# Layer 0, batch 0: the keys' parts and stacks through ScalarE's transfer queue, the queries' through SyncE's

## The chip, the cores and the metric

One Trainium2 chip; the kernel runs on one core. The metric is device time in microseconds (us). The engines are called PE (TensorE), DVE (VectorE), ACT (ScalarE), POOL (GpSimd) and SP (SyncE). SP computes nothing here: it waits on semaphores and issues transfers (DMAs). "SPq" and "ACTq" in a row of the profile are the queues of instructions of those engines.

## The reference

Two layers of adaptive conditioning, attention and a routed feed-forward network work on x of 2 batches x 512 tokens x 128 features. The change touches only the very first stage, the attention of layer 0:

```python
y = jnp.einsum('bnh,boh->bno', x, W) + b[:, None, :]
qkv = y @ w_qkv.T
q, k, v = jnp.split(qkv, 3, axis=-1)
q, k, v = (to_heads(q), to_heads(k), to_heads(v))     # 16 heads of 8
q = q * cos + rotate_half(q) * sin
k = k * cos + rotate_half(k) * sin
attn = jnp.einsum('bhqd,bhkd->bhqk', q, k) / math.sqrt(hd)
attn = jax.nn.softmax(attn, axis=-1)
out = jnp.einsum('bhqk,bhkd->bhqd', attn, v)
```

All four products of queries and keys must be near float32. The kernel gets this from bfloat16 products: each of q and k is split into three bfloat16 parts whose sum is the float32 value, and one product over 72 rows (3 x 3 parts x 8 features) gives all pairs of parts.

## The kernel before

**Parts.** For batch b the kernel numbers queries n = 2b and keys n = 2b + 1. PE computes the projections (L470) and the values (L476); DVE rotates a tensor in three operations (L1059, L1060, L1062). Then the parts are made in turns between ACT and DVE: ACT copies the rotated tensor to bfloat16 (the first part, L1549, semaphore `part_a`), DVE subtracts it (L1043, `res_a`), ACT copies the rest (the second part, L1552, `part_b`), DVE subtracts again (L1047, the third part, `part_c`). Last in each batch ACT copies the values V out of PSUM (L1555, `vaug_ready`). ACT goes through batch 0 and then batch 1 in this order, and the next thing it does is the first exponential (L1639).

**Stacks.** The 72 rows of a head lie across partitions in another order than PE leaves them, so each part goes out to a buffer in DRAM (`parts_layer0`, function `send_parts`, DMA at L336) and comes back as a stack of 72 partitions (function `fetch_stack`, DMA at L345) into QS (queries) and KS (keys). Queries are sent in 3 transfers, keys in 5, since keys are read back in three shifted windows; each transfer has 128 KB. A fetch takes 3 transfers of 24 partitions each. The stacks of batch 0 are fetched in two portions: heads 0 to 3 (3 x 96 KB for queries and as much for keys, semaphore `heads_0`) and heads 4 to 15 (3 x 288 KB for each, `heads_1`). A fetch waits until all sends of its tensor have landed (`parts_out_0` for the queries of batch 0, `parts_out_1` for its keys). All of this is issued by SP, in the order of its program: the 8 sends of batch 0, the 4 groups of fetches, the 8 sends of batch 1, then `neg_rows(0)`, the stacks of batch 1 (`heads_2`, 6 transfers of 384 KB), and `neg_rows(1)`. The functions `send` and `fetch` go through both tensors of a batch.

**Maxima.** PE's `s_max(m)` (L491) computes scores for the row maxima, one product for each of 4 heads x 4 query tiles of a group; DVE reduces each from PSUM (L1073) over three banks in turn, so PE waits for DVE from the fourth product on (`smax_done`). The first product of all waits for `heads_0`, for all rotations, and for the value copies of both batches:

```python
if u == 0 and g in (0, 1, NG):
    pe.wait_ge(S["heads_in"][min(g, 2)], STACK_IN)
if m == 0:
    pe.wait_ge(S["rot_cos"], 8)
    pe.wait_ge(S["vaug_ready"], B)
```

Product 16 begins the second group and waits for `heads_1`. After product 17 stands `neg_t(0)` (L502), which turns the 16 maxima of the first group; DVE copies them (L1080), POOL splits them into three parts (L1831 to L1834, `neg_split`), and SP's `neg_rows(0)` sends them as three more rows of QS (L371, 3 transfers). The scores proper (`scores`, L511) wait for these rows; ACT takes the exponentials (L1639), and PE multiplies them with V (L521). From there on the products for maxima run 28 products ahead of the scores. `neg_rows(1)` does the same for the second group; in SP's program it stands behind the stacks of batch 1.

The change touches `send(0, ...)` and `fetch(0, ...)` in SP's program and ACT's loop over the two batches at L1546 to L1556.

Of the kernel before, what the change touches and what calls it, by code (L numbers as in the profile page):

```python
# [34 lines left out]
B, T = 2, 512  # L35
NT = T // P
H, HD = 16, 8
GH = 4
NG = H // GH
G = B * NG  # L40
PARTS = 3
# [70 lines left out]
def build(nc, a, out):  # L112
    ctx = ExitStack()
    with ctx:
        def sb(name, shape, dt=F32):
            return ctx.enter_context(nc.sbuf_tensor(name, shape, dt))

        S = {}
# [23 lines left out]
        KS = sb("KS", [P, B, H * LW], BF16)  # L142
# [71 lines left out]
        parts = early[:, 0:PW].bitcast(BF16).rearrange("p (n i t) -> p n i t", n=4, i=PARTS)  # L214
# [12 lines left out]
        for n in range(4):  # L227
            k, words = n % 2, PARTS * LW // 2
            buf, at = ((room, (0, 2 * words, 2 * words + 2 * LW)), (early, (6400 - 2 * LW - 2 * words, None, 6400 - 2 * LW)))[n // 2]
# [44 lines left out]
        parts_dram = [nc.dram_tensor(f"parts_layer{n}", [4, WINDOW, HD, H, width], BF16, kind="Internal").ap()  # L274
                      for n, width in enumerate((T, LW))]
# [12 lines left out]
        parts_out = lambda n, layer: 16 * (PARTS if n % 2 == 0 else WINDOW) * (layer + 1)  # L288
        STACK_IN = 16 * STACK_DMAS
        landmark_stacks = lambda b, g: STACK_IN * (b + (2 if g < NG - 1 else 1))  # L290
        first_count = lambda g, it: FIRST_PRODUCTS.index((g, 2 * it + 1)) + 1
        second_count = lambda g, it: SECOND_PRODUCTS.index((g, 2 * it + 2)) + 1
        wn_count = lambda g, it: sum(step < 2 * ITERS for _, step in SECOND_PRODUCTS[:second_count(g, it - 1)])
        SHRINK = 4.0 / 13.0
        LARGE = SHRINK ** -ITERS
# [4 lines left out]
        def _(sp):  # L300
# [30 lines left out]
            def send_parts(n, layer, i, src):  # L331

                sp.wait_ge(S[("part_a", "part_b", ("part_c", "l1_parts")[layer])[i]], (n + 1) if i == 2 else 4 * layer + n + 1)
                dram = parts_dram[layer]
                for w in range(i, PARTS if n % 2 == 0 else WINDOW, PARTS):
                    sp.dma_start(dram[n, w].rearrange("d h t -> (d h) t"), src[:, i, 0:dram.shape[-1]]  # L336
                                 ).then_inc(S["parts_out"][n], 16)

            def fetch_stack(n, dram, layer, heads, done):
                b, width = n // 2, dram.shape[-1]  # L340
                sp.wait_ge(S["parts_out"][n], parts_out(n, layer))
                R = PARTS * HD
                for k in range(PARTS):
                    w = 0 if n % 2 == 0 else k
                    sp.dma_start((QS if n % 2 == 0 else KS)[k * R:(k + 1) * R, b, heads.start * width:heads.stop * width],  # L345
                                 dram[n, w:w + PARTS, :, heads].rearrange("i d h t -> (i d) h t").rearrange("r h t -> r (h t)")
                                 ).then_inc(done, 16)

            sp.wait_ge(S["ones_rows"], 1)
            def send(b, layer, src):  # L350
                for i in range(PARTS):
                    for n in (2 * b, 2 * b + 1):
                        send_parts(n, layer, i, src[n])

            def fetch(b, layer, heads, done):
                for n in (2 * b, 2 * b + 1):
                    fetch_stack(n, parts_dram[layer], layer, heads, done)


            parts0 = [parts[:, n] for n in range(4)]  # L360
            send(0, 0, parts0)
            fetch(0, 0, slice(0, GH), S["heads_in"][0])
            fetch(0, 0, slice(GH, H), S["heads_in"][1])
            send(1, 0, parts0)
            def neg_rows(g):

# [1167 lines left out]
        def _(act):  # L1534
            f = nc.scalar.activation


            act.wait_ge(S["ld_in"], 48)
            for b in range(B):
                if b == 1:  # L1540
# [5 lines left out]
            for b in range(B):  # L1546
                for n in (2 * b, 2 * b + 1):
                    act.wait_ge(S["rot_done"], n + 1)
                    f(parts[:, n, 0, 0:T], qk[:, n % 2, 0:T], ACT.Copy).then_inc(S["part_a"], 1)  # L1549
                for n in (2 * b, 2 * b + 1):  # L1550
                    act.wait_ge(S["res_a"], n + 1)
                    f(parts[:, n, 1, 0:T], res[:, n % 2, 0:T], ACT.Copy).then_inc(S["part_b"], 1)  # L1552
                act.wait_ge(S["const_ready"], 2)
                act.wait_ge(S["v_ps"], b + 1)
                f(V[:, b, :, :, 0:HD], ps[:, (5 * b + 4) % 8, :].rearrange("p (n h d) -> p n h d", n=NT, h=H),  # L1555
                  ACT.Copy).then_inc(S["vaug_ready"], 1)  # L1556


            def copy_out(b, bk):
# [73 lines left out]
            for n in range(G * UN + UN):  # L1633
                g, k, u = n // UN, n // GH, n % UN
# [335 lines left out]
```

## Time and profile before

| | us |
|---|---|
| median of 3 runs | 493.36 |
| the three runs | 493.36, 485.19, 494.69 |
| the profiled execution | 492.47 |
| its span | 490.7 |
| PE busy | 423.5 (86% of the span) |
| DVE busy | 292.6 (60%) |
| ACT busy | 234.0 (48%) |
| POOL busy | 111.0 (23%) |

The rows further down are read like this. A timeline row gives start, length, engine, line, operation, output <- input, the number of instructions merged, and in brackets the idle time before it and what ended it. A row of waits gives who waited for whom, the total, the number and the longest. A row of windows gives a stretch, and in it the busy time of each engine, the clock granted to PE (1.00 is 2.4 GHz, 0.50 is 1.2 GHz), the busy share of the 16 DMA engines and what they moved. The length of an SP row is the time in which the transfer was issued; when it landed is told apart.

### The profile page before, as it was taken

Reading aid. Unit: us, or ns where it says so; the run is one execution under the profiler, and the core shown is the slowest. Engines: PE = TensorE matmul, PEld = TensorE weight load, DVE = VectorE, ACT = ScalarE, POOL = GpSimd, SP = SyncE. Lnnn points to the kernel's source line nnn. Section 1 sums busy time; section 2 is a strip of 40 time slices with the busy share of each in tenths; the row PEclk is TensorE's granted clock in tenths of the full one; section 3 lists DMA queues with packets and bytes.
Section 4 is the critical chain, followed back from the end, with each engine's and each line's share of the span. In section 5 each row is a group of like instructions: output and inputs, shape, how many; then the busy total and the mean of one; then the engine's idle time right before and its main releaser. Section 6 shows DMA issues by size and latency. Waiting matters only on the chain.

```text
span 490.7 us, 7551 instructions
## 1 busy us (share of the span) xinstructions
PE 423.5 (86%) x2675; PEld 245.4 (50%) x2675; DVE 292.6 (60%) x666; ACT 234.0 (48%) x445; POOL 111.0 (23%) x137
## 2 busy tenths in 40 slices
PE   2958979999888898889793987899999999688896
PEld 1411223333322465364451645799889977562544
DVE  1789758887843364655774680466256544854562
ACT  1320647776767635635652554354464345531240
POOL 7201101111120100001542121366146425221000
PEclk9965789999989999999888698899999999997999
DMA  6274725300003000173158100000000000000000
GB/s 181 89 183 132 159 56 108 65 2 2 3 1 61 0 1 1 66 196 90 48 171 177 34 4 3 1 1 0 2 2 1 1 0 1 1 1 0 1 21 22
DMA packets 28242, 23.17 MB, mean 47 GB/s; under 512 B 14214, under 2 KB 25886, under 8 KB 27918
## 3 DMA queue, kind: packets, MB, share of 16 engines
q1 hardware_dynamic: 28206, 22.70, 18.4%
q8 instruction: 21, 0.34, 0.3%
q14 instruction: 15, 0.12, 0.1%
HBM read 17.23 MB, written 5.24 MB: 46 GB/s over the span
## 4 chain that ended last, share of the span: by engine, by line
PE 60%; DVE 12%; ACT 5%; issue 5%; SPq 3%; DMA 2%; POOL 0%; DVEq 0%; ACTq 0%
PE ps L947 8%; PE ps L955 7%; PE ps L521 6%; PE ps L511 5%; PE ps L653 3%; PE ps L491 3%; DMA QS<-negT 2%; PE ps L935 2%; PE ps L829 2%; PE ps L639 2%; PE ps L740 2%; PE ps L882 2%; ACT PT L1639 2%; SPq L345 1%; PE ps L918 1%
## 5 line engine op out<-in xcount | busy, mean ns | idle before, releaser
L1639 ACT ACTIVATE PT<-ps 128x512 f32<-128x512 f32 x128 | 70.0, 602 | 55.8 <-PE ps L511 55.7
L1073 DVE TENSOR_REDUCE negm<-ps 128x1 f32<-128x512 f32 x128 | 81.2, 682 | 21.9 <-PE ps L491 21.7
L491 PE MATMUL ps<-KS,QS 72*128 72x512 bf16 x128 | 57.2, 455 | 7.9 <-DMA KS<-parts_layer 7.7
L1902 POOL TENSOR_TENSOR late<-late 128x544 f32<-128x544 f32 (+1 forms) x36 | 41.8, 1160 | 72.2 <-ACT late L1764 72.1
L947 PE MATMUL ps<-late 128*128 128x136 f32 x384 | 54.3, 286 | 0.9 <-DVE late L1473 0.8
L511 PE MATMUL ps<-QS,KS 75*128 75x512 bf16 x128 | 50.2, 407 | 4.7 <-DMA QS<-negT 3.0
L947 PEld LDWEIGHTS ps<-late 128*128 128x128 f32 x384 | 49.8, 195 | 3.8 <-DVE late L1473 3.4
L1764 ACT ACTIVATE late<-ps 128x544 f32<-128x544 f32 x48 | 29.9, 623 | 43.5 <-PE ps L947 43.5
L1462 DVE SCALAR_TENSOR_TENSOR late<-ps,late 128x544 f32<-128x544 f32 (+1 forms) x36 | 22.8, 636 | 34.8 <-ACT late L1764 34.6
L955 PE MATMUL ps<-late 128*128 128x136 f32 (+1 forms) x288 | 39.3, 277 | 3.3 <-DVE late L1462 3.2
L955 PEld LDWEIGHTS ps<-late 128*128 128x128 f32 x288 | 36.7, 190 | 6.6 <-DVE late L1462 5.2
L521 PE MATMUL ps<-PT,V 128*16 128x512 f32 x256 | 36.5, 643 | 2.7 <-ACT PT L1639 2.0
L511 PEld LDWEIGHTS ps<-QS,KS 75*128 75x128 bf16 x128 | 12.6, 101 | 45.9 <-ACT PT L1639 28.5
L1831 POOL CAST negT<-negR 16x128 bf16<-16x128 f32 (+1 forms) x16 | 4.5, 282 | 108.4 <-issue 69.5
L491 PEld LDWEIGHTS ps<-KS,QS 72*128 72x128 bf16 x128 | 13.2, 104 | 31.1 <-DVE negm L1073 15.1
L1270 DVE TENSOR_REDUCE negm<-ps 128x4 f32<-128x512 f32 x32 | 21.8, 682 | 11.4 <-PE ps L706 11.4
L1699 ACT ACTIVATE PT<-ps 128x512 f32<-128x512 f32 x32 | 18.2, 595 | 15.8 <-PE ps L727 15.6
L1866 POOL TENSOR_TENSOR early<-featT,rsum 128x512 f32<-128x512 f32 x8 | 8.3, 1039 | 74.1 <-DVE rsum L1284 74.1
L1473 DVE SCALAR_TENSOR_TENSOR late<-ps,late 128x544 f32<-128x544 f32 x30 | 21.5, 717 | 3.1 <-PE ps L955 3.0
L1268 DVE TENSOR_REDUCE negm<-ps 128x1 f32<-128x512 f32 x32 | 21.7, 679 | 1.0 <-PE ps L703 1.0
L1737 ACT ACTIVATE PT<-ps 128x512 f32<-128x512 f32 x32 | 19.0, 593 | 3.7 <-PE ps L873 3.7
L727 PE MATMUL ps<-QS,KS 75*128 75x128 bf16 x128 | 13.1, 231 | 8.3 <-DMA QS<-negT 7.3
(246 smaller groups left out, 716.1 us busy)
## 6 DMA issues: line engine op xcount, KB each, us to landing
QS<-parts_layer SPq DMA_DIRECT2D x24, 120.0 KB
KS<-parts_layer SPq DMA_DIRECT2D x24, 120.0 KB
parts_layer<-early SPq DMA_DIRECT2D x16, 128.0 KB, 2.8
parts_layer<-QS SPq DMA_DIRECT2D x8, 160.0 KB, 1.8
parts_layer<-early SPq DMA_DIRECT2D x8, 160.0 KB, 1.9
QS<-parts_layer SPq DMA_DIRECT2D x3, 384.0 KB
KS<-parts_layer SPq DMA_DIRECT2D x3, 384.0 KB
QS<-parts_layer SPq DMA_DIRECT2D x3, 288.0 KB
```

The source lines that it names most:

```text
L491: mm(bank(m % 3), QS0[b][0:PROD, h, tile(u % NT)], KS0[b][0:PROD, h, :], start=True, stop=True).then_inc(S["smax_ps"], 1)
L511: mm(bank(3 + n % 3), KS0[b][0:KROWS, h, tile(kb)], QS0[b][0:KROWS, h, :], start=True, stop=True).then_inc(S["st_ps"], 1)
L521: r = mm(ps[32 * j:32 * j + VW, 6, :], V[:, b, kb, g % NG * GH + j, :], PT[:, kb % 2 * 4 + j, :], start=(kb == 0), stop=(kb == NT - 1))
L947: r = mm(head_ps(l, j, 0, WA), Wl[l][:, j, 0:P], Wl[l][:, j, :], start=True, stop=True)
L955: r = mm(head_ps(l, j, at, w), W2l[l][:, j, 0:P], Dl[l][:, j, at:at + w], start=True, stop=True)
L1073: v.tensor_reduce(negm[:, g % 2, u:u + 1], bank(m % 3), AX.X, ALU.max, negate=True).then_inc(S["smax_done"], 1)
L1268: r = v.tensor_reduce(negm[:, g % 2, c + 4:c + 5], src, AX.X, ALU.max, negate=True)
L1270: r = v.tensor_reduce(negm[:, g % 2, c:c + 4], src.rearrange("p (n m) -> p n m", n=NT), AX.X, ALU.max, negate=True)
L1462: v.scalar_tensor_tensor(out=Dl[l][:, :, at:WA], in0=lane_ps[l][:, :, at:WA], scalar=-1.0 / (7 * scale_of(it)), in1=Wl[l][:, :, at:WA], op ...
L1639: f(PT[:, k % 2 * 4 + n % GH, :], bank(3 + n % 3), ACT.Exp, scale=MAPS).then_inc(S["exp_done"], 1)
L1764: f(W2l[g % LANES], lane_ps[g % LANES], ACT.Copy, scale=15.0 / (13 * scale_of(it))).then_inc(S["w2_ready"], 1)
L1902: g_.tensor_tensor(Fl[l][:, :, at:WA], Wl[l][:, :, at:WA], W2l[l][:, :, at:WA], ALU.subtract).then_inc(S["f_ready"], 1)
```

## The change

The queries' 3 sends and 6 fetches of batch 0 stay with SP. The keys' 5 sends and 6 fetches leave SP's program; a new function `first_keys`, called in ACT's program between batch 0 and batch 1, issues them on ACT's transfer queue. It waits first for the parts, then for the landing of all five sends, and issues the stacks; ACT goes on to batch 1 only behind it. Batch 1 and layer 1 are as they were, and so is what is transferred.

```diff
             parts0 = [parts[:, n] for n in range(4)]
-            send(0, 0, parts0)
-            fetch(0, 0, slice(0, GH), S["heads_in"][0])
-            fetch(0, 0, slice(GH, H), S["heads_in"][1])
+            for i in range(PARTS):
+                send_parts(0, 0, i, parts0[0])
+            fetch_stack(0, parts_dram[0], 0, slice(0, GH), S["heads_in"][0])
+            fetch_stack(0, parts_dram[0], 0, slice(GH, H), S["heads_in"][1])
             send(1, 0, parts0)
...
+            def first_keys():
+                dram, R = parts_dram[0][1], PARTS * HD
+                act.wait_ge(S["part_b"], 2)
+                for w in (0, 3, 1, 4):
+                    nc.scalar.dma_start(dram[w].rearrange("d h t -> (d h) t"), parts[:, 1, w % PARTS, 0:T]
+                                        ).then_inc(S["parts_out"][1], 16)
+                act.wait_ge(S["part_c"], 2)
+                nc.scalar.dma_start(dram[2].rearrange("d h t -> (d h) t"), parts[:, 1, 2, 0:T]).then_inc(S["parts_out"][1], 16)
+                act.wait_ge(S["parts_out"][1], parts_out(1, 0))
+                act.wait_ge(S["ones_rows"], 1)
+                for at, (lo, hi) in enumerate(((0, GH), (GH, H))):
+                    for k in range(PARTS):
+                        nc.scalar.dma_start(KS[k * R:(k + 1) * R, 0, lo * T:hi * T],
+                                            dram[k:k + PARTS, :, lo:hi].rearrange("i d h t -> (i d) h t").rearrange("r h t -> r (h t)")
+                                            ).then_inc(S["heads_in"][at], 16)
...
                 f(V[:, b, :, :, 0:HD], ps[:, (5 * b + 4) % 8, :].rearrange("p (n h d) -> p n h d", n=NT, h=H),
                   ACT.Copy).then_inc(S["vaug_ready"], 1)
+                if b == 0:
+                    first_keys()
```

On ACT, at the program's start, the program before has this (early holds the rotated tensors and their parts, PT the exponentials; a name in brackets is the semaphore waited for):

```order
L1549 ACTIVATE early<-early 128x512 [waits rot_done] x2
L1552 ACTIVATE early<-early 128x512 [waits res_a] x2
L1555 ACTIVATE V<-ps 128x64x8 [waits v_ps,const_ready]
L1549 ACTIVATE early<-early 128x512 [waits rot_done] x2
L1552 ACTIVATE early<-early 128x512 [waits res_a] x2
L1555 ACTIVATE V<-ps 128x64x8 [waits v_ps,const_ready]
L1639 ACTIVATE PT<-ps 128x512 [waits st_ps] x8
```

And the changed program, in which L1566 is the old L1549, L1569 the old L1552, L1572 the old L1555 and L1658 the old L1639:

```order
L1566 ACTIVATE early<-early 128x512 [waits rot_done] x2
L1569 ACTIVATE early<-early 128x512 [waits res_a] x2
L1572 ACTIVATE V<-ps 128x64x8 [waits v_ps,const_ready]
L1543 DMA parts_layer<-early 128x512 [waits part_b]
L1543 DMA parts_layer<-early 128x512 x3
L1546 DMA parts_layer<-early 128x512 [waits part_c]
L1551 DMA KS<-parts_layer 24x2048 [waits ones_rows,parts_out_1]
L1551 DMA KS<-parts_layer 24x2048 x2
L1551 DMA KS<-parts_layer 24x6144 x3
L1566 ACTIVATE early<-early 128x512 [waits rot_done] x2
L1569 ACTIVATE early<-early 128x512 [waits res_a] x2
L1572 ACTIVATE V<-ps 128x64x8 [waits v_ps,const_ready]
```

Eleven transfers, one of them behind a wait for transfers, now stand ahead of the part copies and the value copy of batch 1.

On SP, from the first send on, the program before has this (L336 with early is a send, L345 a fetch, L371 a transfer of maxima):

```order
L336 DMA parts_layer<-early 128x512 [waits part_a,ones_rows]
L336 DMA parts_layer<-early 128x512 [waits part_a]
L336 DMA parts_layer<-early 128x512
L336 DMA parts_layer<-early 128x512 [waits part_b] x2
L336 DMA parts_layer<-early 128x512
L336 DMA parts_layer<-early 128x512 [waits part_c] x2
L345 DMA QS<-parts_layer 24x2048 [waits parts_out_0]
L345 DMA QS<-parts_layer 24x2048 x2
L345 DMA KS<-parts_layer 24x2048 [waits parts_out_1]
L345 DMA KS<-parts_layer 24x2048 x2
L345 DMA QS<-parts_layer 24x6144 [waits parts_out_0]
L345 DMA QS<-parts_layer 24x6144 x2
```

And the changed program, down to the first transfer of maxima (now L372):

```order
L336 DMA parts_layer<-early 128x512 [waits part_a,ones_rows]
L336 DMA parts_layer<-early 128x512 [waits part_b]
L336 DMA parts_layer<-early 128x512 [waits part_c]
L345 DMA QS<-parts_layer 24x2048 [waits parts_out_0]
L345 DMA QS<-parts_layer 24x2048 x2
L345 DMA QS<-parts_layer 24x6144 [waits parts_out_0]
L345 DMA QS<-parts_layer 24x6144 x2
L336 DMA parts_layer<-early 128x512 [waits part_a] x2
L336 DMA parts_layer<-early 128x512
L336 DMA parts_layer<-early 128x512 [waits part_b] x2
L336 DMA parts_layer<-early 128x512
L336 DMA parts_layer<-early 128x512 [waits part_c] x2
```

The sends of batch 1 now stand right behind the queries' stacks, in a queue that the keys' stacks are no longer in.

## Rows read from the trace of the kernel before

**Rows 1.** The page's shares of the chain that ended last, by engine and line
```profile
PE 60%; DVE 12%; ACT 5%; issue 5%; SPq 3%; DMA 2%; POOL 0%; DVEq 0%; ACTq 0%
```

**Rows 2.** The waits from 15 to 70 us: engine, waited for, total, times, longest
```profile
PE ps L491 <- DMA KS<-parts_layer: 7.7, 2, 6.2
...
PE ps L511 <- DMA QS<-negT: 3.0, 1, 3.0
```

**Rows 3.** The timeline of SP from 16 to 62 us
```profile
19.67 3.78 SPq L336 DMA_DIRECT2D parts_layer<-early  x8
24.37 1.13 SPq L345 DMA_DIRECT2D QS<-parts_layer  x3
25.54 1.17 SPq L345 DMA_DIRECT2D KS<-parts_layer  x3
...
27.98 1.40 SPq L345 DMA_DIRECT2D KS<-parts_layer  x3
29.43 4.01 SPq L336 DMA_DIRECT2D parts_layer<-early  x8
43.98 1.89 SPq L371 DMA_DIRECT2D QS<-negT  x3
45.91 1.74 SPq L345 DMA_DIRECT2D QS<-parts_layer  x3
```

**Rows 4.** The timeline of ACT from 18 to 30 us
```profile
18.97 1.18 ACT L1549 ACTIVATE early<-early 128x512 bf16<-128x512 f32 x2
...
21.49 0.58 ACT L1555 ACTIVATE V<-ps 128x512 f32<-128x512 f32 x1
24.27 0.63 ACT L1549 ACTIVATE early<-early 128x512 bf16<-128x512 f32 x1 [2.20 <-DVE early L1062]
...
28.29 0.58 ACT L1555 ACTIVATE V<-ps 128x512 f32<-128x512 f32 x1
```

**Rows 5.** The timeline of all engines from 0 to 60 us: PE's first products, DVE's reductions
```profile
21.02 1.29 DVE L1047 TENSOR_TENSOR early<-early 128x512 bf16<-128x512 f32 x2
...
29.94 9.23 PE L491 MATMUL ps<-KS,QS 72*128 72x512 bf16 x16 [6.22 <-DMA KS<-parts_layer]
...
30.63 9.66 DVE L1073 TENSOR_REDUCE negm<-ps 128x1 f32<-128x512 f32 x16 [1.00 <-PE ps L491]
...
40.65 1.03 PE L491 MATMUL ps<-KS,QS 72*128 72x512 bf16 x2 [1.48 <-DMA KS<-parts_layer]
...
41.47 0.42 PE L502 MATMUL ps<-ident,negm 128*16 128x128 f32 x1
```

**Rows 6.** Line L336, from 18 to 24 us and then from 29 to 34 us: durations, landings
```profile
L336 SPq DMA_DIRECT2D parts_layer<-early x8: 319/445/457, 19.7 to 23.0; - x8
...
DMA to landing us min/median/max: 1.7/1.8/1.9
...
DMA to landing us min/median/max: 3.8/10.4/10.7
```

**Rows 7.** Windows: stretch, us, busy PE, PEld, DVE, ACT, POOL, clock, DMA share, GB/s
```profile
24.00:27.00 3.00, 0.00 (x0) 0.00 (x0) 2.81 (x5) 1.26 (x3) 0.00 (x0) 1.00 0.53 167
27.00:29.90 2.90, 0.00 (x0) 0.00 (x0) 2.28 (x7) 1.72 (x4) 0.00 (x0) 0.50 0.81 188
29.90:40.60 10.70, 9.22 (x16) 1.64 (x16) 9.66 (x16) 0.00 (x0) 0.00 (x0) 0.50 0.80 190
40.60:42.30 1.70, 1.65 (x5) 0.52 (x5) 1.01 (x3) 0.00 (x0) 0.00 (x0) 0.50 0.75 260
42.30:43.90 1.60, 1.48 (x4) 0.21 (x2) 1.60 (x3) 0.00 (x0) 1.33 (x4) 0.50 0.04 13
47.00:54.00 7.00, 7.00 (x22) 1.90 (x21) 5.84 (x9) 3.58 (x6) 0.00 (x0) 0.50 0.79 174
54.00:57.00 3.00, 3.00 (x21) 0.92 (x17) 1.89 (x4) 2.10 (x4) 0.73 (x3) 0.95 0.77 169
```

**Rows 8.** The chain that ended last, its first long piece (start us, us, what)
```profile
59.71 4.50 DMA QS<-negT
```

## The prediction

> **What bounds the kernel now.** I read the page's chain first: PE holds 60% of it and DMA only 2% [rows 1]. That says that transfers matter in few places, and that a gain must come from one of those. Second, the waits of the stretch in which the moved transfers run: PE stands 7.7 us behind `KS<-parts_layer` in two waits, the longer 6.2 us, and 3.0 us behind `QS<-negT` [rows 2]. Third, the timelines, to see how the places hang together [rows 3 to 5]. SP issues the 8 sends of batch 0 from 19.67, the queries' first stack at 24.37, the keys' at 25.54, and the last large fetch ends at 29.38. PE's first product for maxima starts at 29.94, released by the keys' stack. DVE then reduces 16 scores in 9.66 us, 0.60 each, to 40.29, and PE has nothing until product 16 gets `heads_1` at 40.65. Only then comes `neg_t(0)`, at 41.47. Fourth, the windows: PE is idle from 24.0 to 29.9 and the clock is already down to 0.50 by 27 [rows 7].
>
> The waits for data are therefore a series: start of the products, `heads_1`, `neg_t(0)`, the maxima's rows through POOL, SP's issue at 43.98, the stacks of batch 1 behind it at 45.91, and `neg_rows(1)`, which lands at 64.21 and is the first piece of the last chain [rows 3, 5, 8]. What moves `neg_t(0)` moves SP's issue at 43.98, by that the 6 fetches of batch 1 that stand behind it, and by both the landing at 64.21; the rest of the program follows one for one. So the sum is made at `neg_t(0)`, 41.47.
>
> **What the change takes away.** Five sends and six fetches leave SP. The eight sends took 3.78 us in issue, 0.45 each [rows 3, 6]. The queries' third part is ready with ACT's and DVE's work and not with SP's: today its send is the seventh of eight and starts near 22.5; three alone wait only for their parts, and the third part of the queries is the first of the two DVE operations (L1047) that take 1.29 us from 21.02, so it goes out near 21.7 [rows 5]. With 1.8 us to land [rows 6], the queries' stack can be issued at 23.6 in place of 24.37, 0.8 us sooner; its large fetch, behind it, ends its issue at about 26.0. By itself this buys nothing, since PE needs the keys too.
>
> **What it adds on ACT.** `first_keys` begins when V's copy of batch 0 is done, at 22.07 (21.49 + 0.58) [rows 4]. No row shows a transfer issued by ACT. Bounds from SP's: 0.32 us to 0.58 us each, since the shortest of L336 is 0.319 and a third of the 1.74 us row is 0.58; I take 0.45 for a send and 0.43 for a fetch (1.17 and 1.40 us for three) [rows 3, 6].
> - Sends: four from 22.1, the fifth at 23.9. It needs `part_c`, there by 22.4.
> - Landing: 1.8 us in the first eight, 3.8 to 10.7 for those of batch 1, which are sent while stacks are under way [rows 6]. Here the queries' stacks begin at 23.6 beside the last send, so it is a little above the first value: I take 2.2. All keys' parts have landed at 26.1.
> - Six fetches: 2.57 us, to 28.7. The keys' first stack is issued at 26.1 in place of 25.54, the large one ends at 28.7 in place of 29.38.
> - Batch 1 on ACT. Its first copy ran at 24.27; it now starts at 28.7. With nothing missing, the same five operations of batch 0 took from 18.97 to 22.07, 3.10 us, in turns with DVE [rows 4]. V of batch 1 is copied at 31.8; before it was at 28.87.
>
> PE's first product needs both value copies and `heads_0`. `heads_0` was at 29.94, 3.2 us behind the end of its issue at 26.71 [rows 3, 5]; now that issue ends at 27.3, so at 30.5, or at up to 31.5 as the queries' 864 KB stand ahead in the other queue. The value copy is later than either. The wait that goes (SP's issue) is so replaced by one for ACT: start at 31.8, **1.9 us later**.
>
> Covered by what? The 16 reductions then end at 42.15 in place of 40.29. But before, PE and DVE stood until `heads_1` at 40.65, and `neg_t(0)` came 0.82 behind it. If `heads_1` is there in time, products 16 and 17 slip in beside the reductions, and `neg_t(0)` follows the sixteenth at once, at 42.2: only **0.7 us later** than 41.47. About 1.2 of the 1.9 us is paid from the old idle time.
>
> **When does heads_1 land?** From 24.0 to 42.3 the DMA engines moved 3 x 167 + 2.9 x 188 + 10.7 x 190 + 1.7 x 260 = 3521 KB, then stopped (13 GB/s) [rows 7]. That is the stacks (576 + 1728 KB) and the 8 sends of batch 1 (1024 KB), 3328 KB, and the tail of the first sends. So the work is one body that ends at 42.3, and `heads_1` came out at 40.6 since in one queue the keys stood ahead of the sends, whose landing took 10.4 us in the median [rows 6]. Now the sends stand in the other queue, behind the queries alone, and go on beside the keys' large stack: `heads_1` moves towards the end of the body. The body begins up to 0.8 us sooner. Ends: 39.9 (the keys keep their place and gain the 0.7 us) and 42.3 (the keys come last and nothing is gained). I take 41.5; then `neg_t(0)` is at 42.4, **+0.9**. I round the sum to +1.0.
>
> The Trainium skill, "DMA: Bandwidth & Descriptors", section "Queues, rings and completion order", says that each DMA engine goes round robin between the queue rows that have work. By that rule `heads_1` would lie at the upper end and the sum would be +1.6; the trace has just one queue at work and can't show it.
>
> SP's sends of batch 1 wait for ACT's copies: parts at 29.3 to 32.1 in place of 24.9 to 29.1, issue until about 33 in place of 33.44. Nothing is late by that.
>
> After `neg_t(0)` the shift is carried whole. The clock rose between 54 and 57, about 24 us after the products began [rows 7]. If its rise moves by 1.9 and the work by 1.0, then 0.9 us more runs at 0.50, where PE did 22 products in 7.00 us against 21 in 3.00: 0.5 us more, and PE's 3.0 us wait for `neg_rows(1)` [rows 2] covers most of it.
>
> **Sum.** 492.47 + 1.0 = 493.5 by the profiled execution. It lies 0.9 below the median of 493.36, so by the median it would be 494.4. I give 494.0. Bounds of the forecast's own mechanism: with ACT's issues at 0.32 and a landing of 1.7, sends to 23.7, landed at 25.1, fetches to 27.0, value copy at 30.1, reductions to 40.5: -0.9. With 0.58 and a landing of 3.8: fifth send at 24.4, landed at 28.2, fetches to 31.7, value copy at 34.8, start +4.9, less 1.2: +3.7. So 491.6 to 496.2 on the profiled time.
>
> **The rivals.**
> 1. *Two queues fill the DMA engines better.* For it: their share is only 0.53 from 24 to 27 and 0.80 up to 40.6, at 190 GB/s, where 260 GB/s was reached just after [rows 7]. Then `heads_0` and `heads_1` land early, and only the chain through ACT is left. It can't go below its fastest form: -0.9, thus 491.6, or 492.5 by the median. Against: the fetches are the slow part, not their issue (2.57 us of issue, 12 us of drain). The Trainium skill, same page, section "Issuing engines are not separate DMA queues", states that a second issuing engine saves only the issuing time; with that alone the sum would be the forecast's +1.0.
> 2. *ACT's wait for its own sends grows long* (slower). The fifth send shares the DMA engines with the queries' stacks of 1152 KB, issued from 23.6 to 26.0. If it lands like those of batch 1, 10.4 us after its issue [rows 6], ACT is released at 34.3, ends its fetches at 36.9, and V is copied at 40.0: the products begin 10.1 late, less 1.2 is +8.9, 501.4. It decides from a landing over 3.8 us on. Against: the stacks come behind four of the five sends, and the first eight landed within 1.9.
> 3. *No difference.* ACT's delay is just what PE and DVE idled: +0, 492.5 to 493.4. It needs issues of 0.35 us and `heads_1` by 40.6.
> 4. *The clock.* PE's idle time grows from 5.9 to 7.8 us. The clock was down at 27 in either case; if it now comes back several us later than the work does, as much work as PE did in 3.00 us from 54 to 57 takes 7.00 as from 47 to 54 [rows 7]: 4 us more, of which the 3.0 us wait for `neg_rows(1)` hides little once it is used up by the shift. +4 on the forecast's +1.0 gives 497.5.
>
> **How the numbers follow.** Forecast (+0.3 to +3.7) 0.55; rival 1 0.15; rival 2 0.08, of which only its far end reaches 2%; rival 3 0.15; rival 4 0.07. 2% of 493 is 9.9 us, about what a measurement of this kernel can tell from no change, for the three runs lie 9.5 us apart. No case but rival 2 comes near it: slower by over 2% 0.03, faster by over 2% 0.02 (a median that falls in runs like the 485.19 and a gain together), within 2% 0.95. The bounds give 491.6 to 497.5; the runs' spread is the larger part, since one of three lay 8 us below the others: low 487. High 498: the forecast's upper bound by the median, 497.1, and rival 4's 497.5 with a little over.
>
> **What would show it.** Right: V's second copy ends near 31.8 and the first product starts with it; SP's queries' stack at 23.6; ACT idle about 2 us for its sends; `neg_t(0)` at 42.0 to 43.2; product 16 waits under 1 us; landing of `neg_rows(1)` near 65.2; profiled time 493 to 494. Wrong: the first product released by the keys' stack and not by V; `heads_1` before 39.9, which would mean that two queues carry more; a landing of the fifth send over 3.8 us; a time that moved by more than `neg_t(0)` did, which would point to the clock.

## The result and the profile after

The changed kernel is slower. Its first four runs have a median of 497.37 us (494.88 to 501.7), four runs of the kernel before 492.05; the ratio is 1.0207, 95% interval [1.0151, 1.0263]. Measured again beside the kernel before (e5: 12 runs against 29) it is 494.19 against 490.35, ratio 1.0080 [1.0012, 1.0149]. A median is over all runs of a kernel and a ratio compares only its fast ones, so the two need not agree. Single runs of one kernel lie up to 17 us apart, and one run of the kernel before (beside e1 to e4) took 554.76, at a mean granted clock of 0.724. Both intervals lie above 1, so the changed kernel is slower; they only just miss each other, so the size is open: the estimates go from 4 to 10 us. The forecast was 1 us.

The profiled execution took 497.81 us (span 495.9). The same views as before, of the changed kernel. First SP's timeline:

```profile
18.34 2.69 SPq L336 DMA_DIRECT2D parts_layer<-early  x3
22.45 2.38 SPq L345 DMA_DIRECT2D QS<-parts_layer  x6
29.54 3.81 SPq L336 DMA_DIRECT2D parts_layer<-early  x8
48.70 1.89 SPq L372 DMA_DIRECT2D QS<-negT  x3
50.64 1.35 SPq L345 DMA_DIRECT2D QS<-parts_layer  x3
```

ACT's timeline (L1566 is the old L1549, L1572 the old L1555):

```profile
20.66 0.58 ACT L1572 ACTIVATE V<-ps 128x512 f32<-128x512 f32 x1
20.78 1.83 ACTq L1543 DMA_DIRECT2D parts_layer<-early  x4
22.65 0.47 ACTq L1546 DMA_DIRECT2D parts_layer<-early  x1
26.19 2.64 ACTq L1551 DMA_DIRECT2D KS<-parts_layer  x6
28.88 1.15 ACT L1566 ACTIVATE early<-early 128x512 bf16<-128x512 f32 x2 [7.64 <-issue]
30.27 1.23 ACT L1569 ACTIVATE early<-early 128x512 bf16<-128x512 f32 x2 [0.24 <-DVE early L1044]
31.41 0.58 ACT L1572 ACTIVATE V<-ps 128x512 f32<-128x512 f32 x1
```

The timeline of all engines: PE's first products and `neg_t(0)`:

```profile
35.80 10.42 PE L492 MATMUL ps<-KS,QS 72*128 72x512 bf16 x18 [13.41 <-DMA KS<-parts_layer]
...
46.21 0.38 PE L503 MATMUL ps<-ident,negm 128*16 128x128 f32 x1
```

These answer to [rows 3 to 5]. ACT did what it should, within about 1 us: the keys' stacks were issued at 26.19, V of batch 1 was copied by 31.99. But PE did not start then. It stood 13.41 us, released at 35.80 by `KS<-parts_layer`: the keys' first stack came 9.6 us after its issue, where before it was 4.4 us (25.54 to 29.94). From there the 18 products run through without a wait for `heads_1`, and `neg_t(0)` is at 46.21 in place of 41.47. The scores then start at 52.16 in place of 47.45.

Each execution reaches this stage a little sooner or later (here 0.83 us sooner; PE's first eight projection products took 5.41 us in place of 6.65), so below I count from the end of V's first copy, 22.07 before and 21.24 after:

| | first product | `neg_t(0)` |
|---|---|---|
| before | +7.9 | +19.4 |
| changed | +14.6 | +25.0 |
| changed, again (e5) | +14.8 | +25.2 |

In this pair of executions the shift is handed on as foretold. From the chain that ended last, the piece that answers to [rows 8]:

```profile
64.18 5.78 DMA QS<-negT
...
70.00 0.39 PE ps L512
```

`neg_rows(1)` lands at 69.96 in place of 64.21, and the span is 5.2 us longer.

Why was the stack late? The view of the DMA queues tells SP's queue (q1) from ACT's (q10; it carried 1.84 MB, the keys' 5 sends and 6 fetches). For the changed kernel, 26 to 30 us, then 30 to 32, then 32 to 36 (packets, MB, share of 16 engines):

```profile
q1 hardware_dynamic: 73, 0.61, 73.6%
...
q1 hardware_dynamic: 133, 0.22, 43.9%
q10 hardware_dynamic: 46, 0.15, 35.9%
...
q10 hardware_dynamic: 117, 0.68, 81.4%
q1 hardware_dynamic: 184, 0.18, 13.5%
```

Though the keys' stacks were issued from 26.19 on, nothing moved on ACT's queue until 30. All that moved was SP's queue: the queries' large stack of 864 KB, whose issue had ended at 24.83. Then the picture turns round, and ACT's queue has the DMA engines. The queues took turns in blocks of microseconds, here. The trace's records of single packets put it more sharply: the queries' large stack is 72 rows of 12 KB, moved from 25.24 to 32.89, and the first row of the keys' first stack starts at 30.87, 4.7 us after its issue.

### The profile page after: what moved, and what is told of

It is laid out like the page before. It is cut to its first block, busy times and chain, and to the rows that moved or that the text cites. A ratio compares the mean times of both kernels' runs of the same rounds, so it can differ in the third digit from the quotient of the medians.

```text
span 495.9 us, 7552 instructions
## 1 busy us (share of the span) xinstructions
PE 425.5 (86%) x2675; PEld 246.3 (50%) x2675; DVE 292.7 (59%) x666; ACT 234.3 (47%) x445; POOL 111.1 (22%) x137
## 3 DMA queue, kind: packets, MB, share of 16 engines
q10 hardware_dynamic: 936, 1.84, 1.5%
## 4 chain that ended last, share of the span: by engine, by line
PE 60%; DVE 11%; ACT 5%; issue 5%; SPq 2%; DMA 2%; POOL 0%; DVEq 0%; ACTq 0%
PE ps L948 8%; PE ps L956 8%; PE ps L522 6%; PE ps L512 4%; PE ps L654 3%; PE ps L492 3%; DMA QS<-negT 2%; PE ps L936 2%; PE ps L830 2%; PE ps L640 2%; PE ps L741 2%; PE ps L883 2%; PE ps L919 2%; SPq L345 2%; ACT PT L1658 1%
## 5 line engine op out<-in xcount | busy, mean ns | idle before, releaser
L1658 ACT ACTIVATE PT<-ps 128x512 f32<-128x512 f32 x128 | 70.2, 601 | 56.6 <-PE ps L512 56.4
```

What stands on the lines that cost most here:

```text
L1658: f(PT[:, k % 2 * 4 + n % GH, :], bank(3 + n % 3), ACT.Exp, scale=MAPS).then_inc(S["exp_done"], 1)
```

## The experiments

In all texts below, theory T says that the order of issue costs: the queries' large stack went out ahead of the keys' first one. Theory A says that ACT, blocked by its own wait, costs. Theory C says that it is the clock that falls in PE's longer idle time.

**e1: hold the queries' large stack.** In the changed kernel:

```diff
+            sp.wait_ge(S["heads_in"][0], STACK_IN)
             fetch_stack(0, parts_dram[0], 0, slice(GH, H), S["heads_in"][1])
```

> The changed kernel, but SP issues the queries' large stack only when heads_0 is full, so nothing large is in the DMA engines ahead of the keys' first stack. Theory T (order: the keys' first stack came at 35.8 since the queries' 864 KB had been issued 1.4 us before it): heads_0 lands by 30.5, PE's first product starts with V's second copy at about 32.0, neg_t(0) at 42 to 43 in place of 46.2, and the time is 3 to 4.5 us under the changed kernel's. Theory A (ACT's blocked queue is what costs): the first product stays where it was or moves by less than 1 us, and the time stays at that of the changed kernel.

One wait more, and the first product starts with V's copy. The timeline of e1:

```profile
30.68 0.58 ACT L1573 ACTIVATE V<-ps 128x512 f32<-128x512 f32 x1
...
31.40 10.41 PE L493 MATMUL ps<-KS,QS 72*128 72x512 bf16 x18 [8.46 <-ACT V L1573]
...
41.80 0.38 PE L504 MATMUL ps<-ident,negm 128*16 128x128 f32 x1
```

The releaser is now `ACT V`, and the first product is at +10.1, `neg_t(0)` at +20.5: 1.1 us later than before, and 4.5 us sooner than in the changed kernel. From 26 to 30 us its queue view reads

```profile
q10 hardware_dynamic: 146, 0.66, 61.6%
q1 hardware_dynamic: 2, 0.00, 0.0%
```

The first row of the keys' first stack moves at 26.50, 0.9 us after its issue at 25.56. T holds. The median of e1 was 491.79 in 4 runs from 482.52 to 498.23, too few and too wide to tell a time; e6 repeats it.

**e2: only the five sends on ACT.** `first_keys` without its waits for the landing and without its fetches; SP fetches all stacks as before.

> Only the five sends of the keys' parts are on ACT's queue; all stacks are fetched by SP in the order of the kernel before. T: the keys' first stack is issued behind the queries' first one alone, at 25.5 to 26.5, and lands near 30; ACT is free for batch 1 at 23; first product at 29.5 to 30.5, time within 1 us of the kernel before. A rival, that a send on ACT's queue lands late beside SP's transfers (3.5 us for the fifth in the changed kernel): the stack is issued at 26.5 or later and the time is 1 to 2 us over the kernel before.

The timelines of SP and PE in e2:

```profile
22.17 1.16 SPq L345 DMA_DIRECT2D QS<-parts_layer  x3
25.59 1.11 SPq L345 DMA_DIRECT2D KS<-parts_layer  x3
```

```profile
29.47 9.22 PE L492 MATMUL ps<-KS,QS 72*128 72x512 bf16 x16 [7.14 <-DMA KS<-parts_layer]
```

The first product is at +8.5, `neg_t(0)` at +19.9, against +7.9 and +19.4; 489.03 us in 10 runs against 489.19 in 19, ratio 1.0003 [0.9954, 1.0053]. The sends on a second queue cost nothing here and buy nothing: the queries' stack goes out 1.1 us sooner than before by this count, yet the keys' parts land only 3.2 us after their last send was issued at 22.37, and the keys' stack is what PE waits for.

**e3: the order alone, in one queue.** In the kernel before, nothing on ACT:

```diff
-            fetch(0, 0, slice(0, GH), S["heads_in"][0])
-            fetch(0, 0, slice(GH, H), S["heads_in"][1])
+            for n in (0, 1):
+                fetch_stack(n, parts_dram[0], 0, slice(0, GH), S["heads_in"][0])
+                fetch_stack(n, parts_dram[0], 0, slice(GH, H), S["heads_in"][1])
```

> The kernel before, with nothing on ACT's queue; SP only fetches both stacks of the queries ahead of both of the keys. T: the keys' first stack lands behind the queries' large one, at 34 to 36; first product then, neg_t(0) at 45 to 46.5, time like the changed kernel's (4 to 6 us over the kernel before). Theory A or a cost of a second queue: ACT is untouched and there is one queue, so the time stays within 1.5 us of the kernel before.

The timeline of e3:

```profile
25.59 2.42 SPq L345 DMA_DIRECT2D KS<-parts_layer  x6
...
34.51 10.42 PE L492 MATMUL ps<-KS,QS 72*128 72x512 bf16 x18 [12.76 <-DMA KS<-parts_layer]
```

The first product is at +13.6 and `neg_t(0)` at +24.0: 4.6 of the changed kernel's 5.6 us, with ACT untouched and one queue. The stack takes 8.9 us from its issue. 492.84 us in 10 runs, ratio 1.0084 [1.0042, 1.0127], 3.7 us over the kernel before by the medians where 4 to 6 were expected, and as much as e5 finds for the changed kernel. So what the second queue did was mainly to change the order.

**e4: only the fetches on ACT.** `first_keys` without its sends; SP sends all parts as before.

> Only the keys' fetches are on ACT's queue; SP does all eight sends as before. The keys' first stack is issued near 25.5, at the same time as the queries' large stack on SP. T in its strict form (what is issued first keeps the DMA engines): it lands at 30 to 36 according to which is issued first, and DMA work on ACT's queue is small until SP's queue has drained. A: ACT is released for batch 1 at about 28, V's second copy ends at 31.3, the first product starts there, time 1 to 2 us over the kernel before.

SP began its six fetches at 23.97 and ACT its six at 24.44, side by side. The timeline of PE, and the queues from 26 to 30 us:

```profile
33.30 10.42 PE L491 MATMUL ps<-KS,QS 72*128 72x512 bf16 x18 [9.98 <-DMA KS<-parts_layer]
```

```profile
q1 hardware_dynamic: 163, 0.50, 54.8%
q10 hardware_dynamic: 80, 0.23, 26.6%
```

Issued side by side, both queues move, ACT's with less than a third of the bytes. The rows of the keys' first stack go from 25.77 to 31.38, and from 27.20 on rows of the queries' large one move among them. First product +11.6, `neg_t(0)` +22.0, 492.38 us in 4 runs, ratio 1.0137 [1.0045, 1.0229]. ACT's copy of V was ready at 30.41, 2.9 us before the stack; here too the stack decided, and the strict form of T (one queue at a time) fell. Of these two traces, the second queue had no share only in the one where the other's large transfer was well ahead (first row 1 us before the keys' issue, against 2.8 us behind it in e4).

**e5 and e6: the changed kernel and e1 again, for the times.**

> The changed kernel again, beside the kernel before and e6 on one chip, for the size of the loss. If the loss is the keys' first stack alone (theory T), neg_t(0) stands 5 to 6 us later than in the kernel before (counted from the end of V's first copy) and the time is 5 to 8 us over it.

> The kernel of e1 again for its time: its trace has neg_t(0) only 1.1 us later than before, counted from the end of V's first copy. T: 4 to 6 us under e5 and 0 to 2 us over the kernel before. If most of the loss were elsewhere, it would stay within 2 us of e5.

e5: 494.19 us, 3.8 over the kernel before, less than the 5 to 8 expected; its timeline has

```profile
36.30 10.42 PE L492 MATMUL ps<-KS,QS 72*128 72x512 bf16 x18 [13.98 <-DMA KS<-parts_layer]
```

thus the first product at +14.8, and `neg_t(0)` at +25.2. e6: 491.17 us in 12 runs, ratio 1.0031 [0.9978, 1.0084], by the medians 3.0 under e5, where 4 to 6 were expected, and 0.8 over the kernel before. The intervals of e5 and e6 overlap: the times alone don't tell the two kernels apart, and that the wait gives the loss back is shown by the traces. The trace of e6 is less good than e1's:

```profile
31.85 9.22 PE L493 MATMUL ps<-KS,QS 72*128 72x512 bf16 x16 [9.28 <-ACT V L1573]
42.69 1.03 PE L493 MATMUL ps<-KS,QS 72*128 72x512 bf16 x2 [1.62 <-DMA QS<-parts_layer]
```

The first product is again released by V, at +10.9, but now the queries' large stack, held back, comes last: product 16 waits 1.62 us for it and `neg_t(0)` is at +22.6. So holding it gives 2.6 to 4.7 us of the delay of `neg_t(0)` back, and not always all of it.

**e7 to e10: the clock.** In PE's idle time before the first product, products that nobody reads are put in, 13 and 6 of them in the kernel before (e7, e9), 27 and 15 in the changed one (e8, e10):

```diff
+                if m == 0:
+                    pe.wait_ge(S["rot_cos"], 4)
+                    for _ in range(6):
+                        mm(bank(2), wqk[:, 0, :], y0T[:, 1, :], start=True, stop=True)
```

> The kernel before, with 13 float32 products of 128x512 (0.43 us each, 5.6 us, into a PSUM bank that nobody reads) in PE's idle time before the first product for maxima; the output is the same. Theory C (the clock that falls in PE's idle time costs time): the granted clock stays at 1.00 over 27 to 40 or at least rises earlier than 54, the scores from 47 on run at 0.22 to 0.27 us, and the time falls by up to 3 us. Rival: PE waits for DVE and then for neg_rows(1) all the same, so the time stays within 1 us.

> The changed kernel with 27 such products (11.6 us) in the same place, where PE idles 13.4 us. C: the low clock from 24 to 65 us goes or shortens, neg_t(1) and all behind it come up to 3 us earlier, time 2 to 4 us under e5. Rival: neg_t(0) stays at the keys' first stack plus 10.4 us, and neg_rows(1) is set by the stacks of batch 1 behind it: gain below 1.5 us.

Both expectations were built on 0.43 us for a product. The trace counts two matrix instructions for each, 0.86 us, so the fill ran over the gap: the first product came at +12.7 in e7 and +24.1 in e8, and the times were 492.85 (ratio 1.0089 [1.0050, 1.0129]) and 504.18. They test a delay, not the clock, but one thing is seen in e7's windows (the fields are those of [rows 7]):

```profile
24.00:34.00 10.00, 10.00 (x25) 4.30 (x24) 4.26 (x11) 2.35 (x4) 0.00 (x0) 1.00 0.76 186
34.00:39.00 5.00, 3.33 (x10) 0.76 (x8) 4.72 (x8) 0.00 (x0) 0.00 (x0) 1.00 0.74 164
39.00:47.00 8.00, 7.56 (x15) 1.36 (x14) 8.00 (x15) 0.00 (x0) 1.39 (x4) 0.51 0.27 91
```

With no idle gap at all, PE's clock is 1.00 to 39 and then falls to 0.50 all the same, after 5 us in which PE, waiting for DVE, was busy 3.33 of 5.00.

> The kernel before with 6 float32 products in PE's idle time: e7 showed that one takes 0.86 us and not 0.43, so that 13 of them ran over the gap and put the first product off by 4 us. 6 take 5.2 us and end before the stack is in. Theory C: the clock stays up longer, the time falls by 1 to 3 us. Rival, from e7, where the clock fell at about 39 all the same while PE worked at DVE's pace: the first product and neg_t(0) stay where they were (8 and 19.4 us behind the end of V's first copy), and the time stays within 1.5 us of the kernel before.

> The changed kernel with 15 such products, 12.9 us in a gap of 13.4 to 14. C: the low stretch of 41 us shortens and the time falls by 2 to 4 us under e5. Rival: neg_t(0) stays 25 to 26 us behind the end of V's first copy, the landing of neg_rows(1) follows it, and the gain is below 1.5 us.

e9: fill from 22.12 to 27.44, first product +8.8, `neg_t(0)` +20.4; 491.19 us in 10 runs, ratio 1.0085 [1.0011, 1.0159]. The low stretch did begin later: the clock from 27 to 35 is 0.77, where it was 0.50. No gain; rather a loss of 2 us, of which 1.0 stands in `neg_t(0)` of this one trace. e10: the fill ends as the first product begins at 34.59, +13.6; `neg_t(0)` is at 44.8, +23.8, so the stack was in by then, a little sooner than in e5. The time is 495.69 in 4 runs, ratio 1.0269 [1.0112, 1.0425]; e5's ratio, beside other runs of the kernel before, is 1.0080, so there is no gain here either. e10's windows:

```profile
27.00:35.00 8.00, 8.00 (x21) 3.39 (x20) 2.88 (x8) 2.87 (x5) 0.00 (x0) 1.00 0.84 199
...
54.00:65.00 11.00, 10.67 (x50) 2.67 (x48) 8.21 (x15) 6.92 (x13) 1.40 (x4) 0.83 0.76 161
```

Against the changed kernel's, where PE idled and then ran slowly throughout:

```profile
54.00:65.00 11.00, 11.00 (x35) 2.53 (x34) 6.51 (x11) 5.06 (x9) 1.39 (x4) 0.50 0.78 160
```

50 products in place of 35 in this stretch, and still no shorter time. Theory C as the cause of the loss finds no support. It isn't excluded for a part of it, since the fill has a cost of its own: e9 is slower than the kernel before.

**e11 and e12: hold the sends of batch 1.** The forecast said that these sends take DMA time from the keys' large stack. e11 is the kernel before, e12 is e2, each with

```diff
+            sp.wait_ge(S["heads_in"][1], STACK_IN)
             send(1, 0, parts0)
```

> The kernel before, but SP sends batch 1's parts only when heads_1 is full. If those sends take DMA time from the keys' large stack, heads_1 comes by 38, product 16 does not wait, and neg_t(0) stands 18.3 to 18.6 us behind the end of V's first copy in place of 19.4: 1 us gained, time 0 to 1.5 us under the kernel before. Rival: the sends stand behind the stack in the queue and take nothing; product 16 waits as before, and the stacks of batch 1 come later: no gain or a loss of 1 to 3 us.

> e2 (the keys' five sends on ACT, all stacks on SP in the old order) with the sends of batch 1 held as in e11, as a version that might beat both. Expected: neg_t(0) 18.5 to 19 us behind the end of V's first copy; time 0 to 2 us under the kernel before. Rival as for e11.

In e11 the sends went out at 40.03, and PE's timeline reads

```profile
29.14 9.23 PE L492 MATMUL ps<-KS,QS 72*128 72x512 bf16 x16 [5.83 <-DMA KS<-parts_layer]
40.06 1.03 PE L492 MATMUL ps<-KS,QS 72*128 72x512 bf16 x2 [1.69 <-DMA KS<-parts_layer]
```

`heads_1` comes at the same time with the sends out of the way, 18.4 us behind V's first copy against 18.6. In its window from 24 to 40 us

```profile
24.00:40.00 16.00, 9.22 (x16) 1.64 (x16) 14.44 (x27) 2.83 (x5) 0.00 (x0) 0.58 0.62 148
```

the stacks alone move 148 GB/s at a DMA share of 0.62. In the kernel before the same window has 182 GB/s at 0.75: the sends use DMA time that the stacks do not. The rival holds, for sends that stand behind the stacks in one queue. The times are 492.41 (ratio 1.0114 [0.9981, 1.0248], which decides nothing) and 492.07 (1.0147 [1.0059, 1.0235], slower), where up to 2 us of gain was expected. Neither beats the kernel before, nor does any version that was run.

## Why the prediction was wrong

- **What bounds the stage.** Right: a series from the first product over `neg_t(0)` to `neg_rows(1)`, and what moves `neg_t(0)` moves the landing. In the raw times of the two profiled executions `neg_t(0)` moved by 4.7, the landing of `neg_rows(1)` by 5.8, the span by 5.2. That "the rest of the program follows one for one" is not borne out beyond this pair: e5 has `neg_t(0)` as late, and a span of 488.8, shorter than the 490.7 before.
- **What the change takes away.** Right. The queries' stacks went out 1.2 us behind V's first copy (22.45 against 21.24); 1.5 was foretold.
- **What ACT pays.** Right in kind, and nearly in size: sends of 0.46 us and fetches of 0.44 against 0.45 and 0.43 assumed. The keys' stack was issued at 26.19 against 26.1, and V's second copy ended at 31.99 against 31.8, but this near only because the stage began 0.83 us sooner: behind V's first copy they are at +5.0 and +10.8 against +4.0 and +9.7. The term that was off is the landing of the fifth send, 3.5 us after its issue, where 2.2 was taken, within the bound of 3.8.
- **The step that failed.** "`heads_0` was at 29.94, 3.2 us behind the end of its issue at 26.71 [rows 3, 5]; now that issue ends at 27.3, so at 30.5, or at up to 31.5 as the queries' 864 KB stand ahead in the other queue. The value copy is later than either." It was at 35.8, so the value copy (31.99) was not the later one. The 864 KB were seen and priced at 1 us, from no row. e3 prices the same order in one queue at 5.7 us of the first product, e1 takes it away and brings back the forecast's own form of the start, with `ACT V` as the releaser and `neg_t(0)` at +1.1 against +0.9 forecast. The price could be worked out from the rows that were at hand: at 190 GB/s [rows 7] 864 KB (of 1024 bytes) are 4.7 us. That was not done.
- **heads_1.** Foretold at 41.5, from the idea that the sends of batch 1, now in the other queue, go on beside the keys' large stack and push it towards the end of the DMA work. In the changed kernel product 16 did not wait, since the products themselves were late, but the packets show when the stack came: its rows move from 32.62 to 39.96, and the queue's last packet is at 40.00. Behind V's first copy that is +18.8, against +18.6 before and +19.4 foretold. So it was hardly pushed back: of the sends' 1.05 MB, 0.70 moved from 38.5 to 42, when the keys' stack was nearly done. e11 has the sends behind the stack in one queue, and there they take nothing from it. (The 3328 KB of the stacks and sends are of 1024 bytes, the 3521 KB moved are of 1000; in one unit 113 are left over and not 193. Nothing hangs on it.)
- **The rule of the Trainium skill.** The prediction drew on the Trainium skill, "DMA: Bandwidth & Descriptors", section "Queues, rings and completion order", by which each DMA engine goes round robin between queue rows, and drains a whole packet of descriptors from one before it switches. Taken as an even share, that would have given the keys' first stack half the bandwidth from 26.2 on. The changed kernel's trace shows no even share, with 0.61 MB to none from 26 to 30 us; e4's, with both issued together, has 0.50 to 0.23 MB. The measurement decides on the share. Whether turns of whole packets can come out as such a block, no run here shows. By the Trainium skill, same page, section "Issuing engines are not separate DMA queues", transfers of all issuing engines run on the same DMA engines, and a second one saves only the time of issuing. e2 agrees, ratio 1.0003: the second issuing engine gave no bandwidth.
- **The rivals.** Rival 1 (better filled DMA engines) is out: e2 gains nothing, and the changed kernel, which moved 193 GB/s from 24 to 40 against 182 before, is slower all the same. Rival 2 had the right sign and the wrong transfer: it let the keys' sends wait behind the queries' stacks, and it was the keys' fetch that did. It was priced by the right kind of row (10.4 us for a transfer behind stacks) but given 0.08. Rival 3 is out. Rival 4, the clock: the low stretch did grow, 0.50 from 27 to 54 before and from about 24 to 65 after, but e9 and e10 win nothing by shortening it; as said there, that leaves room for a small part.
- **The range and the time.** 497.37 lies in the range of 487 to 498, which the spread of the runs had made wide; that is no merit of the mechanism. The forecast's +1.0 us is about a quarter of the smaller estimate, 3.8, and a tenth of the larger.

Open: why a queue that was served first keeps the DMA engines (e3 and e4 show that order decides, not by what rule), and why `neg_t(0)` moved by 1.1 us in e1 and 3.2 in e6 (the held rows of the queries moved from 33.18 to 39.54 in e1, from 33.97 to 42.19 in e6). Also open is the true size: e5's profiled execution took 490.75 us with `neg_t(0)` as late as in the first one, which took 497.81. They part behind that stage: from 70 to 166 us the clock is 1.00 in e5 and 0.96 in the first one, over the span 0.923 and 0.914.

The spread of all these times goes with that clock. Of the 17 runs of the kernel before beside e9 to e12, the two at 0.943 took 481.2 us, and the three at 0.920 took 490.7 to 492.8; a line through the 29 runs beside e5 gives an estimate of 4.4 us for 0.01. By this line e5's runs lie 1.7 us (give or take 1.2) over the kernel before at equal clock, of the 3.1 by which the means of all runs differ; the rest goes with a clock that was lower in the mean, 0.921 against 0.924. How much of that the change itself causes, by its longer low stretch, is not shown. For e3, by a line through the runs beside it (without the 554.76), the estimate is 3.4 of 3.9.

## What to carry to other kernels

Before a transfer is moved to another queue, write down what is in flight when it is issued, in bytes, and divide by the rate that the trace shows: in e3 and in the changed kernel the small urgent stack waited for the large one issued before it, in the same queue and in another, and the second queue had removed the program order that kept the large one behind. Price the wait, don't guess it. If work is split over two queues, add the wait that restores the priority (here one line, e1), and then ask what is left to gain; here nothing was seen (e6: ratio 1.0031 [0.9978, 1.0084]), since the stage waited for the later of two tensors.

## What the runs showed of the hardware that was not expected

- In the changed kernel ACT's queue moved nothing for 4.7 us after its stacks were issued, while SP's moved 0.61 MB from 26 to 30 us, and later had 0.68 MB to SP's 0.18; in e1, with nothing large ahead, its first row moved 0.9 us after the issue.
- Stacks alone (24 partitions a transfer) moved 148 GB/s at a DMA share of 0.62 (e11); with sends beside them 182 at 0.75, and the stacks landed no later.
- PE's clock fell to 0.50 with no idle gap ahead (e7), when PE was paced by DVE and busy 3.33 us of 5.00.
- A transfer issued by ACT costs it 0.44 to 0.46 us, as one issued by SP does, and its last send took 3.5 us to land where the first four took 2.0.
